# A decoder layer's routing, placed differently under its experts

### What does this kernel compute?

```python
def _L0_ffn_ref(x, Wm, bm, expert_emb, W1, b1, W2, b2, Wo, bo):
    h = x @ Wm + bm
    t = h.reshape(bs * L_ * H, HD)
    logits = t @ expert_emb
    w = jax.nn.softmax(logits, axis=-1)
    topw, topi = jax.lax.top_k(w, K)
    hmid = jax.nn.gelu(jnp.einsum('td,edi->tei', t, W1) + b1, approximate=False)
    eo = jnp.einsum('tei,eio->teo', hmid, W2) + b2
    sel = jnp.take_along_axis(eo, topi[:, :, None], axis=1)
    comb = (sel * topw[:, :, None]).sum(axis=1)
    out = comb.reshape(bs, L_, d)
    return out @ Wo + bo
```

### Which lines change?

The high part of a routing product comes two places of the order (two GELUs) after the product. Choosing takes two steps after each second product in place of one. The turn comes at the tenth pair of second products of a chunk in place of the fourteenth, and the store of the gates before the loads for products 24 to 27 in place of those for 28 to 31. The twelve copies that stack the heads go in three portions of four, before the loads for products 12, 16 and 20, in place of all before those for product 8.

```diff
@@ def expert_order
-        return {(0, 1): [("prod", c * KD)], (1, 1): [("prod", c * KD + 1)], (3, 1): [("gate", c)], (4, 1): [("expd", c)],
-                (CHAIN // 2 + 6, 1): [("turn", c)]}
-
-    order += [("prod", 0), ("prod", 1), ("gate", 0), ("expd", 0)]
+        return {(0, 1): [("prod", c * KD)], (0, 3): [("high", c * KD)], (1, 1): [("prod", c * KD + 1)], (1, 3): [("high", c * KD + 1)],
+                (3, 1): [("gate", c)], (4, 1): [("expd", c)], (9, 1): [("turn", c)]}
+
+    order += [("prod", 0), ("high", 0), ("prod", 1), ("high", 1), ("gate", 0), ("expd", 0)]
...
                 order.append(("second", given + n))
-                step = 2 * (t - 5) + n
-                if c + 1 < NC and 0 <= step < CHAIN:
-                    order.append(("chain", (c + 1, step)))
+                for step in (4 * (t - 5) + 2 * n, 4 * (t - 5) + 2 * n + 1):
+                    if c + 1 < NC and 0 <= step < CHAIN:
+                        order.append(("chain", (c + 1, step)))
@@ def phase_experts, SyncE
-            def stack_heads(c):
+            def stack_heads(c, portions=(0, 1, 2)):
                 sp.wait_ge(ring_read, ring["prod", (c + 1) * KD - 1] + 1)
                 if c >= 2:
                     sp.wait_ge(a_ready, (c - 1) * BLPC)
-                for rows, src in enumerate((th, tl, th)):
+                for rows in portions:
+                    src = (th, tl, th)[rows]
                     for h in range(4):
...
-                if i % HPC == 2 * WB and c + 1 < NC:
-                    stack_heads(c + 1)
-                if i % HPC == HPC - WB and c + 1 < NC:
+                if i % HPC in (3 * WB, 4 * WB, 5 * WB) and c + 1 < NC:
+                    stack_heads(c + 1, (i % HPC // WB - 3,))
+                if i % HPC == 6 * WB and c + 1 < NC:
                     store_gates(c + 1)
@@ ScalarE
-                if kind == "prod":
+                if kind == "high":
                     high_part(what)
```

More of the change, by code:

```diff
@@ L1391, in phase_experts @@
         order = expert_order(NBLK, NHALF, LAG)
-        ring = {item: n for n, item in enumerate(i for i in order if i[0] not in ("first", "expd", "chain"))}
+        ring = {item: n for n, item in enumerate(i for i in order if i[0] not in ("first", "high", "expd", "chain"))}
         def units(j):
@@ L1544, in _ @@
                     first(what)
-                if kind in ("first", "expd", "chain"):
+                if kind in ("first", "high", "expd", "chain"):
                     continue
```

### Where does the old version spend its time?

One profiled execution on the slowest core, in us unless ns is written; L12 is line 12 of the kernel. 1 busy time (PEld: TensorE's weight loads), 2 busy tenths in 40 slices (PEclk: granted clock), 3 DMA queues, 4 the chain that ended last, 5 costly groups with the idle time before them and its releaser, 6 DMA issues. The chain is left out here.

```text
span 1216.2 us, 18319 instructions
## 1 busy us (share of the span) xinstructions
PE 1079.4 (89%) x6617; PEld 622.9 (51%) x6617; DVE 776.8 (64%) x1754; ACT 680.5 (56%) x826; POOL 260.4 (21%) x297
## 2 busy tenths in 40 slices
PE   6889999999999999873899999894699899899997
PEld 4654443443443344362799998783343443443443
DVE  5669898888888888368556665476345355454443
ACT  4641376667766677734233333223478678578784
POOL 0001010011111111362400000215434234333443
PEclk9876699999999999986999999795799999899998
DMA  3000000000000000032100000004464564554642
GB/s 106 1 9 1 1 1 1 2 2 2 2 1 2 1 3 2 2 137 63 39 0 0 0 0 0 12 1 101 95 139 91 127 144 93 139 132 101 138 105 69
DMA packets 24618, 56.70 MB, mean 47 GB/s; under 512 B 4990, under 2 KB 15870, under 8 KB 20350
## 3 DMA queue, kind: packets, MB, share of 16 engines
q1 hardware_dynamic: 24544, 55.74, 18.7%
HBM read 46.02 MB, written 3.15 MB: 40 GB/s over the span
## 5 line engine op out<-in xcount | busy, mean ns | idle before, releaser
L713 ACT ACTIVATE att_prob<-att_banks 128x1024 f32<-128x1024 f32 (+3 forms) x320 | 270.6, 897 | 164.2 <-PE att_banks L671 162.9
L1561 ACT ACTIVATE ffn_hid<-ffn_banks 128x1024 f32<-128x1024 f32 x256 | 243.3, 1028 | 76.8 <-PE ffn_banks L1514 76.7
L735 DVE TENSOR_REDUCE att_pmax<-att_banks 128x1 f32<-128x512 f32 x384 | 242.4, 684 | 26.7 <-PE att_banks L649 25.8
L649 PE MATMUL att_banks<-keep_kst,keep_qst 62*128 62x512 f32 (+3 forms) x640 | 219.3, 482 | 11.1 <-DVE att_pmax L739 3.7
L649 PEld LDWEIGHTS att_banks<-keep_kst,keep_qst 62*128 62x128 f32 x640 | 102.2, 198 | 178.9 <-DVE att_pmax L735 106.6
L1659 DVE SCALAR_TENSOR_TENSOR keep_v<-ffn_banks,keep_b,keep_attn 128x512 f32<-128x512 f32 x128 | 95.4, 750 | 149.5 <-PE ffn_banks L1522 117.6
L1514 PE MATMUL ffn_banks<-ffn_stack,keep_w 98*128 98x512 f32 x512 | 162.3, 435 | 26.4 <-ACT ffn_hid L1561 15.6
L1479 POOL TENSOR_TENSOR keep_v<-keep_v 128x512 f32<-128x512 f32 x96 | 129.3, 1347 | 213.1 <-DVE keep_v L1659 208.8
L1514 PEld LDWEIGHTS ffn_banks<-ffn_stack,keep_w 98*128 98x128 f32 x512 | 89.6, 197 | 126.5 <-ACT ffn_hid L1561 93.3
L671 PE MATMUL att_banks<-keep_qst,keep_kst 64*128 64x512 f32 (+3 forms) x640 | 147.4, 402 | 5.5 <-ACT att_prob L713 5.4
L685 PE MATMUL att_banks<-att_prob,keep_vh 128*32 128x512 f32 (+3 forms) x1280 | 151.8, 548 | 0.1
(11 more groups left out here) (226 smaller groups left out, 1532.9 us busy)
## 6 DMA issues: line engine op xcount, KB each, us to landing
keep_attn<-scratch_gates SPq DMA_DIRECT2D x128, 256.0 KB, 4.9
ffn_stack<-ffn_th SPq DMA_DIRECT2D x32, 128.0 KB, 2.3
keep_attn<-in_x SPq DMA_DIRECT2D x4, 512.0 KB, 7.5
keep_x<-in_x SPq DMA_DIRECT2D x4, 512.0 KB, 7.3
ffn_stack<-ffn_tl SPq DMA_DIRECT2D x16, 128.0 KB, 2.3
out<-keep_x SPq DMA_DIRECT2D x4, 512.0 KB, 6.1
keep_wf<-in_ctx SPq DMA_DIRECT2D x1, 1664.0 KB, 7.2
keep_wf<-in_ctxT SPq DMA_DIRECT2D x1, 1602.0 KB, 9.9
```

The source lines that it names most:

```text
L649: return pe.matmul(banks[:, bank, 0:width], qst[rows, at(query(g, h, qb * P), P)], kst[rows, at(key(g, h, c * CH), width)], start=True, st ...
L713: act.activation(prob[:, k % plan.SLOTS, heads, off:CH], banks[:, 2 * pair:2 * pair + 2, off:CH], ACT.Exp, scale=SCALE).then_inc(exp_done, 1)
L735: return dve.tensor_reduce(out, banks[:, bank, 0:width], AX.X, ALU.max)
L1561: act.activation(hid[:, first:first + len(own), :], banks[:, A + UB * (j % AS):A + UB * (j % AS) + len(own), :], ACT.Gelu).then_inc(gelu_d ...
```

### How long did it take before?

| what | value |
|---|---|
| device time, median of 3 (lowest, highest) | 1222.32 us (1217.91, 1225.9) |
| profiled execution: its device time | 1218.17 us |
| profiled execution: its span | 1216.2 us |
| expert phase in it | about 826 to 1216 us |
| busy over the whole span | PE 1079.4 us, DVE 776.8 us, ACT 680.5 us, POOL 260.4 us |
| GELU (L1561) | 256 of 1028 ns |
| gate multiply (L1659) | 128 of 750 ns |
| VectorE at L1659 waited for the load of gates | 28.5 us in 5 waits, the longest 8.8 us |
| ScalarE at L1570 (high part) waited for TensorE | 28.5 us in 8 waits, the longest 9.2 us |

### Faster or slower?

Faster: a run takes 1.6% less time than it did.

The changed kernel takes 1202.23 us (1199.74 to 1204.09), beside 1220.72 us for the kernel before in the same comparison: a ratio of 0.9842, 95% interval 0.9802 to 0.9883. It is 18.5 us faster, where 13.5 us were forecast (1208.8 us from 1222.3). The profiled execution took 1203.14 us with a span of 1201.2 us, which is 15.0 us under the span of before. From the first second product to the end of the execution there are 338.8 us after and 356.6 us before, 17.8 us less. The missing 3 us lie ahead of that point, in stages that are the same in both kernels: the first second product starts at 862.5 us after and at 859.6 us before.

A forecast was written before the change was run, and what follows sets the result against it. The prediction took TensorE and ScalarE, both nearly full in the expert phase, as the bound. Its terms summed as 1222.3 - 10.5 - 6 + 3 = 1208.8 us; it predicted 1209 us, range 1200 to 1220.

The forecast's parts named there:

- Choosing in half as many visits: Expert phase: two choosing steps per visit fill VectorE as full as the other engines; charged 1 us per chunk, 3 us.
- The boundary: Three chunk boundaries: earlier turn and store remove stalls of 3.5 us each (2 us idle, 1.5 us slow clock), saving 10.5 us.
- The high parts: Around six routing products: high part two GELUs later spares ScalarE's wait, 1 us of the 1.48 us each, 6 us.
- The copies in portions: Copies that stack the heads, issued in portions: counted as nothing.
- The other side: Full VectorE holds TensorE's ring 1.4 us at twelve pairs, 17 us; late low parts cancel 6 us gain; about 1229 us.
- the second saving: Pairs around routing products: ScalarE no longer waits before the next GELU; 1 us for each of six, 6 us.

### Why the prediction held, and where its sizes were off

**The main cause.** The 18.5 us come from two waits that were taken off TensorE's path. The larger in the traces is the stall at the three chunk boundaries: SyncE issues its transfers in order, and a store that waited for the next chunk's gates stood ahead of the loads that VectorE needed next. With the turn of the gates put back to its late place, and the store with it, the kernel took 1211.96 us in place of 1201.98, 10.0 us more, and the waits for loaded gates were back. The other is the high part of the routing products: with it put back right behind the product, the kernel took 1212.3 us, 10.3 us more, and the high parts moved alone made the kernel before 9.7 us faster (ratio 0.9919, 0.9895 to 0.9942). Choosing in half as many visits, which the early turn needs, takes 4.3 us of this back. Each of the three is the difference of two kernels and stands clear in single pairs of their traces; their sum, 16.0 us, leaves 2.5 us of the 18.5 to noise and to what the parts do to one another.

**The boundary, forecast at 10.5 us.** Right, in mechanism and nearly in size. Three stalls at 3.5 us each were forecast from the idle time and the slow clock of one boundary. Undoing the turn and the store cost 10.0 us by the medians and 9.8 us in the trace; between the traces of before and after it is 12.3 us. (The 5.76 us that the forecast called VectorE's wait is the length of the load in the chain; VectorE itself waited 5.5 us.) The forecast spoke of the earlier turn and the earlier store together, and only the turn matters: with the store alone back in its old place the kernel took 1201.98 us (ratio 0.9828, 0.9807 to 0.9848), since a store that finds its gates ready holds nothing back.

**The high parts, forecast at 6 us.** The mechanism was right, and this is the term that was mis-sized: it measured 10.3 us undone and 9.7 us alone by the medians, 8.5 us between the traces of before and after and 7.2 us in the trace of the high parts moved alone. The forecast took the distance of a pair with no other product beside it, 4.37 us, plus the routing product's 1.39 us as the floor, 5.76 us, so that 1.48 us could be won at best, and cut that to 1 us because VectorE's low part frees the bank later. The floor was wrong for both kinds of pair. Beside the first product of a chunk the distance became 5.30 us, under the floor, and 1.94 us were won. Beside the second it became 6.47 us in two of the three chunks, and 0.77 us were won: a combination stands in that pair, which without a product takes 5.10 us, so its own floor was 6.49 us. That the single figure of 1 us came no further from the mean of 1.4 us in these pairs is in part luck. The later low part cost next to nothing, 0.9 us in three waits of TensorE's weight loads.

Why a chunk's first routing product costs 0.93 us of distance and not its 1.39 us, the chain of a pair without one shows (the kernel after; L1515 are first products of the experts and L1562 is the GELU):

```profile
944.17 0.68 PE ffn_banks L1515 x2
...
944.87 1.03 ACT ffn_hid L1562
...
945.95 0.73 PE ffn_banks L1515 x2
```

Beside its second products (1.85 us) and first products the pair has a GELU of 1.03 us on its chain, for which TensorE waits. With the routing product there, the chain is 1.85 us of second products, 0.67 us of first products, 1.38 us of the routing product and 1.41 us of first products, and no GELU: the routing product took the GELU's place. Adding a duration to a distance is only right when the engine that it is added to sets the whole distance, as it does, nearly, in the pair with the combination.

ScalarE's timeline after, at such a place, shows what is left of its wait:

```profile
953.60 1.03 ACT L1562 ACTIVATE ffn_hid<-ffn_banks 128x1024 f32<-128x1024 f32 x1 [0.59 <-PE ffn_banks L1515]
954.98 0.69 ACT L1571 ACTIVATE ffn_th<-ffn_banks,keep_bcol 128x512 fp32r<-128x512 f32 x1 [0.35 <-PE ffn_banks L1692]
955.57 1.93 ACT L1562 ACTIVATE ffn_hid<-ffn_banks 128x1024 f32<-128x1024 f32 x2
```

The high part waits 0.35 us for its product, where it had waited 2.89 us at the same product before the change.

**Choosing in half as many visits, forecast at a cost of 3 us.** Right in sign and about right in size: with the late turn, the kernel with two steps per visit took 1211.96 us and the one with one step 1207.69 us, 4.3 us less; in the pairs where VectorE chooses it is 2.9 us between the traces of these two and 3.1 us between before and after. It was forecast from VectorE's fill, 4.2 us of work in a 4.37 us pair and 5.6 us where a combination is split. The trace adds what the forecast did not have: one choosing step (L1624) grew from 0.68 to 1.67 us where it began inside a GpSimd add, 1 us per chunk by itself. What share of the cost is this step and what share the fill was not measured, so that the size came out is in part luck.

**The copies in portions, forecast at nothing.** With all twelve copies back in one row the ratio was 0.9849 (0.9821 to 0.9877) beside 0.9842 for the whole change. Right, as far as these intervals tell.

**The other side.** The forecast's strongest way to a slower kernel was a VectorE that holds TensorE by 1.4 us at each of twelve pairs. It does hold it, by 1.6 us at the seventh pair of the first chunk and 1.1 us at that of the second (in the traces with two steps per visit and with one, the late turn in both), where the long step falls or right behind it; the other pairs lose 0.4 us at most. The late low parts that were to cancel the second saving did not.

### What carries over to other kernels?

In a queue that is issued in order, a transfer that waits for something late holds back every transfer behind it, however long their data have been ready: look at what stands ahead of a load before blaming the load, and make the waited-for data early rather than moving the store. An engine that serves two chains should get the work of the side chain when its input has long been there, a few items after the producer. Before adding a duration to a steady distance, look at the chain of that distance; if another engine's work stands in it, part of the addition can be free.

### What did the runs show of the hardware?

**A VectorE step beside a GpSimd add.** These are VectorE's step and GpSimd's add in the timelines of the kernel after:

```profile
903.23 1.67 DVE L1624 SCALAR_TENSOR_TENSOR ffn_rest<-ffn_first,ffn_shifted 128x512 f32<-128x512 f32 x1
```

```profile
902.68 1.67 POOL L1480 TENSOR_TENSOR keep_v<-keep_v 128x512 f32<-128x512 f32 x1 [0.31 <-DVE keep_v L1660]
```

The step begins 0.55 us into the add and ends 0.55 us after it: 1.67 us in place of the 0.68 us that it takes where no add is running as it begins. The add is 1.67 us here too, where others take 1.27 us; it began while a step of VectorE with two tiles from SBUF was running. The Trainium skill's page "SBUF — State Buffer", section "Who interferes with whom", says that a VectorE instruction with two inputs in SBUF contends with a GpSimd instruction that reads SBUF, and that the order of issue decides which of them is blocked. The traces agree. With two steps per visit (five kernels, three chunks each) this step begins 0.55 us into an add all 15 times and takes 1.65 to 1.67 us, ending 0.55 us after the add; with one step per visit (three kernels) it never begins inside an add and takes 0.68 us all nine times. The gate multiply, which reads PSUM and one tile from SBUF, begins inside an add some 280 times in the eight traces and takes 0.74 to 0.75 us each time. That two tiles from SBUF make the difference is so shown by the traces; that it is a port they share is the page's account, which no run here can test.

**The clock after a stall.** A pair of second products takes 1.85 us at the full clock, and 3.17 us right after the boundary's stall. A pair like it also appears behind the gate logits, where TensorE idles beside ScalarE's exponential, but not in every execution and not in every chunk. These are the windows of one and the same stretch of work, the sixth pair of the third chunk and all up to the next pair (columns as above). The kernel after:

```profile
1063.73:1070.00 6.27, 6.27 (x32) 2.95 (x31) 4.52 (x6) 4.04 (x6) 3.34 (x2) 0.73 0.17 54
```

The kernel with only the copies put back:

```profile
1060.31:1064.96 4.65, 4.65 (x32) 2.58 (x31) 3.45 (x6) 4.05 (x6) 2.38 (x2) 1.00 0.00 0
```

The same 32 matmuls take 6.27 us at a granted clock of 0.73 and 4.65 us at 1.00, though the idle time alone does not decide it: in the changed kernel TensorE idled 1.4 us in the fifth pair of the second chunk and of the third, and the pair behind took 4.65 us at 1.00 in the one and 6.27 us at 0.73 in the other. Single pairs from the third to the ninth of a chunk wander by about 1.5 us for this reason, so a difference of that size there is put down to a part of the change only where single pairs and VectorE's timeline show it.
